# Two-layer transformer on one core: the first half of the expert's output goes through ScalarE and GpSimd instead of VectorE

## The edit

VectorE's `add_expert` in turn C is taken out. ScalarE copies the slot of turn C to a new tile `csum` with `copy_half`, behind the exponential of the turn that follows, and GpSimd adds `csum` to `x1` with `add_half`, between `combine` and `weigh`. TensorE waits for the copy (`half_copied`) instead of the add (`ffn_added`) before it writes that slot again. The wait for `biased` moves with the adds.

```diff
--- before.py
+++ after.py
@@ -143,6 +143,7 @@
         lz = sb("lz", [P, T, NS * H1])
         optT = sb("optT", [P, P])
         osum = sb("osum", [P, C])
+        csum = sb("csum", [P, C])
         fcol = sb("fcol", [P, H1])
         frow = sb("frow", [P, P])
 
@@ -200,10 +201,12 @@
         q_in = [sem("q_in0"), sem("q_in1")]
         l_scores, l_max, l_slots = sem("l_scores"), sem("l_max"), sem("l_slots")
         h_ready, tile_seen, gaps_seen = sem("h_ready"), sem("tile_seen"), sem("gaps_seen")
+        sum_seen = sem("sum_seen")
         c1_step, c1_in, sel_step = sem("c1_step"), sem("c1_in"), sem("sel_step")
         f_out, f_in, last_opt = sem("f_out"), sem("f_in"), sem("last_opt")
-        biased, ffn_done, ffn_added, sum_copied, last_ready = (
-            sem("biased"), sem("ffn_done"), sem("ffn_added"), sem("sum_copied"), sem("last_ready"))
+        biased, ffn_done, ffn_added, sum_copied, half_copied, last_ready = (
+            sem("biased"), sem("ffn_done"), sem("ffn_added"), sem("sum_copied"), sem("half_copied"),
+            sem("last_ready"))
         h_done, comb, comb_e, f_done, opt_ready, o_done, o_ready, stored = (
             sem("h_done"), sem("comb"), sem("comb_e"), sem("f_done"), sem("opt_ready"), sem("o_done"),
             sem("o_ready"), sem("stored"))
@@ -529,10 +532,18 @@
                                    cst[0:k, 3:4].unsqueeze(2).broadcast_to([k, FC, P]), ALU.add).then_inc(sel_step, 1)
                 pool.wait_ge(sel_step, 3)
 
+            def add_half(t):
+
+                pool.wait_ge(half_copied, t + 1)
+                pool.wait_ge(biased, 2)
+                xv = x1[:, bass.ds(t, 1), :].rearrange("p a c -> p (a c)")
+                pool.tensor_tensor(xv, xv, csum[:], ALU.add).then_inc(ffn_added, 1)
+
             def add_sum(t):
 
                 pool.wait_ge(sum_copied, t + 1)
                 pool.wait_ge(ffn_added, t + 1)
+                pool.sem_inc(sum_seen, 1)
                 xv = x1[:, bass.ds(t, 1), :].rearrange("p a c -> p (a c)")
                 pool.tensor_tensor(xv, xv, osum[:], ALU.add).then_inc(o_ready, 1)
 
@@ -543,9 +554,11 @@
             pool.tensor_tensor(outb[:, 2, :], outb[:, 0, :], outb[:, 1, :], ALU.add).then_inc(biased, 1)
             pool.wait_ge(biased, 1)
             pool.tensor_tensor(x1[:], x1[:], outb[:, 2:3, :].broadcast_to([P, T, C]), ALU.add).then_inc(biased, 1)
+            pool.wait_ge(biased, 2)
 
             with pool.Fori(0, T - 1) as t:
                 combine(t)
+                add_half(t)
                 weigh(t)
                 add_sum(t)
 
@@ -745,6 +758,13 @@
                 act.activation(hT[:, 2 * g:2 * g + 2, :].rearrange("p a b -> p (a b)"), ps[:, b, 0:2 * P], ACT.Relu
                                ).then_inc(h_ready, 1)
 
+            def copy_half(t, b):
+
+                act.wait_ge(ffn_done, t * 2 + 1)
+                if later(t):
+                    act.wait_ge(ffn_added, t)
+                act.activation(csum[:], ps[:, b, 0:C], ACT.Identity).then_inc(half_copied, 1)
+
             def copy_sum(t, b):
 
                 act.wait_ge(o_done, t + 1)
@@ -758,6 +778,8 @@
                     b = 2 * slot(t, p)
                     if isinstance(turn, tuple):
                         exp_half(t, turn, b)
+                    if p > 0 and order[p - 1] == "C":
+                        copy_half(t - 1, 2 * slot(t, p - 1))
                     if p > 0 and order[p - 1] == "D":
                         copy_sum(t - 1, 2 * slot(t, p - 1))
                     if lagged and p == 3:
@@ -1078,16 +1100,10 @@
                 dve.wait_ge(o_done, T - 1)
                 dve.tensor_tensor(optT[:], vT[:, tok(T - 1)], ps[:, b + 1, 0:P], ALU.mult).then_inc(last_opt, 1)
 
-            def add_expert(t, b):
-
-                dve.wait_ge(ffn_done, t * 2 + 1)
+            def finish(t, b):
+
+                dve.wait_ge(o_done, t + 1)
                 dve.wait_ge(biased, 2)
-                xv = x1[:, bass.ds(t, 1), :].rearrange("p a c -> p (a c)")
-                dve.tensor_tensor(xv, xv, ps[:, b, 0:C], ALU.add).then_inc(ffn_added, 1)
-
-            def finish(t, b):
-
-                dve.wait_ge(o_done, t + 1)
                 xv = x1[:, bass.ds(t, 1), :].rearrange("p a c -> p (a c)")
                 dve.tensor_tensor(xv, xv, ps[:, b, 0:C], ALU.add).then_inc(last_ready, 1)
 
@@ -1096,8 +1112,6 @@
                     b = 2 * slot(t, p)
                     if isinstance(turn, tuple):
                         max_half(t, turn, b)
-                    if turn == "C":
-                        add_expert(t - 1, b)
 
             maxima(0, list(enumerate(FIRST))[EARLY:], False)
             with dve.Fori(1, T) as t:
@@ -1461,7 +1475,7 @@
                 elif isinstance(turns[q], tuple):
                     pe.wait_ge(l_slots, t * NC + (HALVES.index(turns[q]) + 1))
                 elif turns[q] == "C":
-                    pe.wait_ge(ffn_added, t)
+                    pe.wait_ge(half_copied, t)
                 elif turns[q] == "D":
                     pe.wait_ge(sum_copied, t)
                 else:
```

More of the change, by code:

```diff
@@ L1079, in weigh_last @@
                 dve.tensor_tensor(optT[:], vT[:, tok(T - 1)], ps[:, b + 1, 0:P], ALU.mult).then_inc(last_opt, 1)
-            def add_expert(t, b):
-                dve.wait_ge(ffn_done, t * 2 + 1)
-                dve.wait_ge(biased, 2)
-                xv = x1[:, bass.ds(t, 1), :].rearrange("p a c -> p (a c)")
-                dve.tensor_tensor(xv, xv, ps[:, b, 0:C], ALU.add).then_inc(ffn_added, 1)
             def finish(t, b):
                 dve.wait_ge(o_done, t + 1)
+                dve.wait_ge(biased, 2)
                 xv = x1[:, bass.ds(t, 1), :].rearrange("p a c -> p (a c)")
```

## What the kernel has to compute

```python
# layer 2, xn = layernorm(x)
q, k, v = split(xn @ w_in.T + b_in)               # 16 heads of 8
att = softmax(einsum('blhd,bmhd->blmh', q, k) * scale, axis=2)
opt = einsum('blmh,blhd->blhd', att, v)           # v at l, not at m
h   = relu(einsum('bnh,bhf->bnf', xn, w1) + c1)   # expert: 128 -> 512
ffn = einsum('bnf,bfh->bnh', h, w2) + c2          # 512 -> 128
x   = x + opt @ w_out.T + b_out + ffn
```

## Baseline

| | before |
|---|---|
| median of three runs | 849.05 us |
| profiled execution: its time | 849.07 us |
| profiled execution: its span | 847.3 us |
| busy over the span: VectorE, ScalarE, TensorE, GpSimd | 786.0 (93%), 776.8 (92%), 625.5 (74%), 209.4 us (25%) |
| busy in 500 to 540 us (layer 2): VectorE, ScalarE | 39.82, 39.88 of 40.00 us |
| the maximum, `L952`: count, mean of one | 512, 1213 ns |
| the exponential, `L654`: count, mean of one | 512, 1088 ns |

### Profiler output for the unedited kernel

How to read it: one execution, slowest core, us unless ns; L and a number is a source line. 1 busy time by engine, 2 the same in 40 slices (tenths; PEclk the granted TensorE clock), 3 DMA queues, 4 the chain that set the end, 5 groups by cost and what they waited for, 6 DMA issues and landing times.

```text
span 847.3 us, 14073 instructions
## 1 busy us (share of the span) xinstructions
PE 625.5 (74%) x3276; PEld 312.6 (37%) x3276; DVE 786.0 (93%) x1495; ACT 776.8 (92%) x1831; POOL 209.4 (25%) x312
## 2 busy tenths in 40 slices
PE   5679999999975676766667676666767666676766
PEld 4668888888751121212212121221212122121212
DVE  6788878887879999999999999999999999999997
ACT  3687887788778999999999999999999999999997
POOL 4724544554434202020120202012020201202020
PEclk9999999999985555555555555555555555555555
DMA  6000111111122100100010010001001000100100
GB/s 180 2 1 18 27 34 38 28 29 36 38 46 56 20 16 10 25 3 22 3 22 16 10 25 3 22 3 22 16 10 25 3 22 3 22 16 10 25 3 6
DMA packets 94904, 19.39 MB, mean 23 GB/s; under 512 B 85659, under 2 KB 94628, under 8 KB 94756
## 3 DMA queue, kind: packets, MB, share of 16 engines
q1 hardware_dynamic: 94884, 19.16, 10.9%
HBM read 11.68 MB, written 4.32 MB: 19 GB/s over the span
## 4 chain that ended last, share of the span: by engine, by line
ACT 39%; issue 30%; PE 23%; DVE 5%; SPq 1%; ACTq 1%; DMA 1%; POOL 0%; DVEq 0%
ACT ps L654 37%; PE ps L1254 4%; PE ps L1273 4%; PE ps L1302 4%; PE ps L1318 4%; PE ps L1285 3%; PE ps L1394 2%; DVE yTs L814 1%; PE ps L1258 1%; PE ps L1259 1%; DVE st L786 1%; PE ps L1319 0%; PE ps L1385 0%; DVE sp L910 0%; ACT fT L738 0%
## 5 line engine op out<-in xcount | busy, mean ns | idle before, releaser
L952 DVE TENSOR_REDUCE lnm<-ps 128x1024 f32 (+1 forms) x512 | 589.0, 1213 | 3.4 <-PE ps L1324 0.9
L654 ACT ACTIVATE ps<-ps,lnm 128x1024 f32<-128x1024 f32 x512 | 557.1, 1088 | 5.5 <-DVE lnm L952 3.6
L1324 PE MATMUL ps<-kst,xnT 48*128 48x512 bf16 x1024 | 297.6, 604 | 163.0 <-ACT ps L654 118.6
L1324 PEld LDWEIGHTS ps<-kst,xnT 48*128 48x128 bf16 x1024 | 51.4, 101 | 373.9 <-ACT ps L654 296.0
L654 ACT ACTIVATION_READ_ACCUMULATOR ps<-ps,lnm (+1 forms) x512 | 100.7, 197 | 0.0
L635 ACT ACTIVATE sp<-sp,z 128x128 f32<-128x128 f32 x256 | 98.7, 392 | 0.5 <-DVE z L910 0.5
L453 POOL TENSOR_TENSOR sp<-sp,z 128x512 f32<-128x512 f32 x64 | 65.2, 1039 | 104.8 <-DVE z L940 104.8
L910 DVE CUSTOM_DVE_ANT_0 sp<-ps,biasm 128x128 f32<-128x128 f32 x240 | 53.2, 287 | 9.0 <-PE ps L1273 7.4
L506 POOL TENSOR_TENSOR optT<-vT,frow 128x128 f32<-128x128 f32 x15 | 6.8, 453 | 195.3 <-DMA frow<-scr_f 195.3
L1442 PE MATMUL ps<-xkT 128*128 128x128 f32 x128 | 38.6, 459 | 18.3 <-ACT ps L654 18.2
L1431 PE MATMUL ps<-xn1T,xkT 128*128 (+1 forms) x128 | 50.8, 501 | 0.0
(11 more groups left out here) (181 smaller groups left out, 670.1 us busy)
## 6 DMA issues: line engine op xcount, KB each, us to landing
xnT<-scr_q SPq DMA_DIRECT2D x64, 96.0 KB, 2.4
kst<-parts SPq DMA_DIRECT2D x96, 32.0 KB
scr_q<-parts SPq DMA_DIRECT2D x16, 96.0 KB, 2.0
xs<-in_L_attn_x SPq DMA_DIRECT2D x4, 256.0 KB, 3.3
biasm<-in_alibi SPq DMA_DIRECT2D x1, 1024.0 KB, 5.1
scr_q<-parts SPq DMA_DIRECT2D x16, 64.0 KB, 1.8
out<-x SPq DMA_DIRECT2D x16, 64.0 KB, 1.6
frow<-scr_f SPq DMA_DIRECT2D x15, 64.0 KB
```

The lines of the kernel that those rows point to most:

```text
L654: act.activation(bank(b, 2), bank(b, 2), ACT.Exp, bias=col(lnm), accum_out=col(lz)).then_inc(l_slots, 1)
L952: dve.tensor_reduce(lnm[:, bass.ds(t, 1), i:i + 1].rearrange("p a b -> p (a b)"), bank(b, 2), AX.X, ALU.max, negate=True).then_inc(l_max, 1)
L1324: last = pe.matmul(ps[:, b + n, :], qst[r:r + ROWS, h, :], kst[r:r + ROWS, c, h, :], start=True, stop=True)
```

## On the chip

Change in run time: +0.16%.

The changed kernel took 850.62 us (median of 22 runs, 848.87 to 851.60), the one before 849.12 us in its 22 runs beside it: a ratio of 1.0016, 95% interval 1.0010 to 1.0022. It is slower by about 1.5 us by the medians, and the interval excludes 1.

A forecast was written before the change was run, and what follows sets the result against it. The prediction took a ring of TensorE, VectorE and ScalarE, the latter two without idle time, to bound layer 2. Copy cost minus returned add gave -0.05 to +0.04 us a tile, -0.75 to +0.6 over 15: 849.1 us, range 847.0 to 851.2.

The forecast's parts named there:

- The forecast of no great difference: Whole kernel: 849.1 us predicted, range 847.0 to 851.2, with chance 0.50 of staying within 0.2% of the kernel before.
- the sum behind it: Per tile of layer 2: copy's cost 0.14 us minus 0.10 to 0.19 returned; over 15 tiles -0.75 to +0.6 us.
- What either engine does besides lengthens the tile: Layer 2: VectorE and ScalarE have no idle time, so extra work on either appears to lengthen the tile; no size given.
- The removed add gives back 0.10 to 0.19 us: VectorE, turn C: removing the 0.27 us add returns 0.10 to 0.19 us a tile, allowing about 0.1 us for handover.
- The copy costs 0.14 us, like the one of the attention sum: ScalarE, each tile: the new copy spaces exponentials 1.27 us apart, as around the attention sum's copy, 0.14 over usual.
- the step on the slot: Turn C's slot is freed later, behind the next exponential; attention sum and hidden layer slots already do that; no cost added.
- GpSimd's add costs nothing: GpSimd, each tile: its new add falls in the long wait for the factors and should cost nothing.
- The strongest way to the slower side: Turn C: matmul wait hides the removed add, later slot delays TensorE, copy's whole 0.27 us counts: 4 us, 853 us.

## Afterwards

### Why the prediction was right, and where its terms were off

The change made the kernel slower by about 1.5 us (850.62 against 849.12), because ScalarE's new copy stands behind an exponential and ahead of TensorE's next use of a score slot, where ScalarE can win back only 0.04 us at each exponential and the slot has no time to spare. It lengthens each of the 15 tiles by 0.16 to 0.17 us, while the add that VectorE lost gave back only 0.07 to 0.08. The difference, 0.09 us, is what a tile grew by, from 37.08 to 37.17 us. Two runs show this most directly: with the same copy one turn earlier, where ScalarE waits for scores anyway, a tile took 37.00 us; with the add left out and no copy at all, 37.01.

**The forecast of no great difference, 849.1 us, with 847.0 to 851.2: the time lies in the range, the sum behind it missed.** The time is 1.5 us over the likeliest value, and the difference to the kernel before is 0.16%, within the 0.2% that was counted as the same. But the sum ran from -0.05 to +0.04 us a tile, at most 0.6 us in all, and the tiles grew by 0.09 each, 1.3 us in all. Both terms of the sum were off, and in the same direction; that the time still fell into the range is owed to the range being wider than the sum.

**"What either engine does besides lengthens the tile", since neither has time to win it back: right for VectorE, in part for ScalarE.** With VectorE's add and ScalarE's copy both in, a tile took 37.25 us, the 0.17 of the copy on top of the 37.08 with the add. But it holds only where the engine has no wait of its own. In turn C, in which a score slot holds the first half of the expert's output, the scores that follow come late, and ahead of their exponential ScalarE has a wait of 0.12 us; a copy that stands there is free. And ScalarE does win time back: behind the copy its exponentials start 1.09 us apart, not 1.13. VectorE's maxima never come closer than 1.13 us, and the 0.15 us by which the copy's delay held up one of them remained in the length of the tile.

**The removed add gives back 0.10 to 0.19 us: too much.** The reasoning was right, that the scores behind the matmuls of turn C come hardly before the add starts, but the handover from TensorE to VectorE was put at about 0.1 us. In the trace after, the scores end at 630.46 and the maximum starts at 630.61, 0.15 us later. Counted from the scores' end at 629.35 in the trace before, 0.15 us lead to 629.50, 0.10 after the add's start, so that 0.09 of the 0.19 returns; the estimate of 0.1 us would have given 0.14 by the same working, so the lower bound of 0.10 does not follow from it. Measured with the add left out: 0.07 to 0.08 us.

**The copy costs 0.14 us, like the one of the attention sum, and the later slot nothing: too little.** The spacing across the copy was 1.26 us, 0.13 over the usual, as forecast. What failed is the step on the slot, that the slots of the attention sum and the hidden layer "live with that already". TensorE, held up until the copy is done, writes the scores of a half whose maximum then comes 0.15 us late and whose exponential starts 0.08 us later than the usual spacing, more than the 0.04 that ScalarE had won back. With a copy of another tile in the same place, and TensorE not waiting for the slot, the copy cost 0.12 to 0.13 us a tile; the copy of the change cost 0.16 to 0.17. With no copy and no add, but TensorE held off the slot until the next exponential was done, a tile took 37.00 us: the wait without the copy cost nothing.

**GpSimd's add costs nothing: right.** With it and the copy one turn earlier a tile took 37.00 us, against 37.01 without either; and the copy cost its 0.17 us also when GpSimd didn't add it.

**The strongest way to the slower side, 853 us, with the whole 0.27 us of the copy added to the tile and the removal worth nothing: its direction came true, not its size.** The later slot did delay TensorE, but successive instructions of ScalarE overlap: a copy of 0.27 us moved the next exponential by 0.13. The Trainium skill's "ScalarE: Activation LUTs", section "What ACT_TABLE_LOAD costs", says that back-to-back activations overlap by about 93 ns; here the next exponential starts 0.15 us after the copy does, an overlap of 0.12.

The Trainium skill's "Perfetto Trace Analysis", section "Optimizing Scalar/DVE Operations", says that offloading some work from a saturated VectorE to ScalarE or GpSimd may make sense. Here both engines were at 92 to 93% of the span, and by the length of a tile the same offload was a loss of 0.09 us in one place and a gain of 0.08 in the place one turn earlier.

### What to carry to other kernels

Where several engines pass a few buffers round and two of them have next to no idle time, a busy share doesn't tell what an instruction costs; the spacing of the repeated instruction around it does, and in these traces the length of the repeated tile showed differences of some 0.02 us when whole runs scattered by 2 to 3 us. In such a kernel, try to put moved work ahead of an instruction that waits for something else at that point, not behind one that has just been fed. And before an instruction is taken off an engine, look at whether what follows it on that engine would be ready any sooner.

### What the runs showed of the hardware

VectorE's records of the maximum, 1217 ns in the mean, hide its waits: two maxima that started 1.24 us apart, with 0.11 us of waiting between them over the usual 1.13, show 0.02 us without a record, because the first one's record is longer than the undisturbed spacing. And a ScalarE copy of 128x128 float32 took 268 ns from PSUM (the changed kernel) and 297 ns from SBUF (the copy of another tile), in 15 executions of each that differ by at most 2 ns.
